# A hybrid attention block on eight cores: the first stage in another order

## The edit

- VectorE: the two scaled halves of `ownh` are made one step earlier and one step later among the gates' steps, `tri_l` gets a semaphore of its own (`tri_ready`), and the product with the triangle waits for that and no longer for `scan_set`, which comes with the last step of `setup_scan` (`sel` and `rowm`). The steps of `gate` stand closer together. The first two steps of `setup` (signs and means of weights) come between the steps of `gate` and ahead of `vg`, and no longer between `vg` and the first `am`.
- TensorE: the query and the key product come ahead of the value product, and fewer products on zeros stand ahead of the gates' product; the first step of `setup` comes behind the product with the triangle.
- ScalarE: the wait for the constants stands ahead of the first `by_head` and no longer at the head of the stream; the exponential of the gates stands ahead of that of the query; both exponentials of `before_block` come behind the first two of `decay`, and the next two of `decay` ahead of the first `yT`.
- GpSimd: `xnb` (which now needs only the scan's norm and the centred weights) is made first and `xb` second, with `xb_ready` waited for accordingly.
- The rest of the four strings is reordered in places up to the end of the kernel.

The strings as a whole, and all other lines:

```diff
@@ -92,20 +92,20 @@
 
 
 PE_ORDER = (
-    "hhbhhhhhhhfhhhfkkhkuhhhhfhhhkhhhkfddfuddyskuyysdysmdmyykmdhmsyosomymoyodmskwoswoyowyywxxzxwxtzwaatwzaxxz"
-    "xxaxxvtzxxzaavvvtazeaxxvxaxeaxexvexaxeaxxvtxxvxaxeaxaxaaatxeavxxaxeaxaxaeaxaxaxeaxxaxtvxaxaaxaxavaaatvva"
-    "eaaaeaeaaaevvveeeeee"
+    "hhhbhhhhhfhhfhkhkhhhfuhhhhkkkfddfuddyskyuyysdmsdmhykymshhmhdhoysomdmoyymoskwsowoywyyowxxzxxwztwaatwvzxxa"
+    "zaxxvvxvxtxzexaaztaavexaxexxvxaxaexxeaxxvtxxvxaxeaxaxazaxeataevxaxaxaxeaxaxexaxaxavtxaxxaaaxxaxavaaatvva"
+    "eaaaeaaeaaevvveeeeee"
 )
 ACT_ORDER = (
-    "nvsskskkskkkkspssupsyskbkymsmsmmmyommooossomowowoywwoowwzwxxzaxwxzzwazwzaazxxaaexxaaeaaeeaaxeaxaaaaxxeaa"
-    "aaaaeaeaaaaxzxaaaaaaaxeaxaaaeaaaaaeeeee"
+    "nvssksskkkkkksussppssykbkmymsmmsmosmymoosomoowowoywwoowzwwxxzaawxxwzzaazezxxzaaaxxeaaeaeaaxxeawaaaaexxaa"
+    "aaaeeaazaaaxaxaaaaaaaxexaaaaeaaaaaeeeee"
 )
 DVE_ORDER = (
-    "ncncccccgcgcgcgkgcgkgggggkuuqqgsusqqysysysmymyqqymssosommymoyymssqqwsoowyywyxxxxzwwzxxzxxxxxxzzzexxexxzx"
-    "exxxexxxxxxexxexxxexxxxxxexxxxxxxeeeeeeeee"
+    "ncnccccccgggcgggkggkcgugcugkqqssguqqyyysssmmqysyymqsosommymyosymsqsqwoowyyywxxxxzwwzxxzxxxxxexezzzxxzxxe"
+    "xxxxexxxxxxexxeexxxxxxxxexxxxxxxxeeeeeeeee"
 )
 POOL_ORDER = (
-    "bnpbbpbsnuussmvmmsmosoososwowowtttzwtwzwazttzaaattaaaettattaaeattattaaaae"
+    "nvbbpbsbuupsnsmmmmsosoosowsowowttzwttawawzaazttzttaaeattattaeattaattaaaae"
 )
 
 
@@ -266,6 +266,7 @@
         zeros_ready = sem("zeros_ready")
         set_dve = sem("set_dve")
         scan_set = sem("scan_set")
+        tri_ready = sem("tri_ready")
         sgn_ready = sem("sgn_ready")
         mean_ps = sem("mean_ps")
         wts_ready = sem("wts_ready")
@@ -549,13 +550,13 @@
 
             def norm(_):
                 yield
+                pool.wait_ge(xn_scan, C)
+                pool.wait_ge(wout_ready, 1)
+                pool.tensor_tensor(xnb[:, :, :], xn[:, :, :], row_vector(vec, VEC_BOUT), ALU.add).then_inc(xb_ready, 1)
+                yield
                 pool.wait_ge(x_in, 16)
                 pool.wait_ge(vec_ready, 1)
                 pool.tensor_tensor(xb[:, :, :], x0[:, :, :], row_vector(vec, VEC_LNB), ALU.add).then_inc(xb_ready, 1)
-                yield
-                pool.wait_ge(xn_scan, C)
-                pool.wait_ge(wout_ready, 1)
-                pool.tensor_tensor(xnb[:, :, :], xn[:, :, :], row_vector(vec, VEC_BOUT), ALU.add).then_inc(xb_ready, 1)
 
             def spreads(_):
                 def spread_state(n):
@@ -671,7 +672,6 @@
             act.dma_start(cst[:, :], consts).then_inc(consts_in, 16)
             act.dma_start(cbf[:, :], consts_bf).then_inc(masks_in, 16)
             act.preload_act_table_set("natural_log_exp_and_others")
-            act.wait_ge(consts_in, 16)
 
             def root(mean_var, c, n, done, nth):
 
@@ -757,6 +757,7 @@
                     act.activation(eqk[:, n, :], eqk[:, n, :], ACT.Exp, scale=-1.0).then_inc(elu_exp, 1)
                 for n in range(2):
                     yield
+                    act.wait_ge(consts_in, 16)
                     by_head(act, 0, n)
                 yield
                 act.wait_ge(ktok_ps, 1)
@@ -1001,7 +1002,7 @@
                 mm.then_inc(gates_ps, 1)
                 yield
                 pe.wait_ge(alog_ready, 1)
-                pe.wait_ge(scan_set, 1)
+                pe.wait_ge(tri_ready, 1)
                 for c in range(C):
                     mm = pe.matmul(ps[0:PARTS * QUAD, BK_Y[0], c * LB:(c + 1) * LB],
                                    alogm[:, c, :, :, :].rearrange("p n q k -> p (n q k)"), tri_l[:, :], start=True, stop=True)
@@ -1022,11 +1023,11 @@
                 yield
                 pe.wait_ge(xnt_scan, 1)
                 pe.wait_ge(front_in, 16)
+                pe.matmul(ps[:, BK_Y[1], :], w[:, W_Q:W_Q + D], xnT[:, :], start=True, stop=True).then_inc(qk_ps, 1)
+                yield
+                pe.matmul(ps[:, BK_G, :], w[:, W_K:W_K + D], xnT[:, :], start=True, stop=True).then_inc(qk_ps, 1)
+                yield
                 project(xnT, w[:, W_V:W_V + D], BK_E[0]).then_inc(val_ps, 1)
-                yield
-                pe.matmul(ps[:, BK_Y[1], :], w[:, W_Q:W_Q + D], xnT[:, :], start=True, stop=True).then_inc(qk_ps, 1)
-                yield
-                pe.matmul(ps[:, BK_G, :], w[:, W_K:W_K + D], xnT[:, :], start=True, stop=True).then_inc(qk_ps, 1)
                 yield
                 pe.wait_ge(qk_ready, 2)
                 for c in range(C):
@@ -1256,7 +1257,8 @@
                 yield
                 for q in range(NQ):
                     rows = slice(LB * q, LB * q + LB)
-                    dve.tensor_copy(tri_l[rows, :], tri[rows, rows])
+                    ins = dve.tensor_copy(tri_l[rows, :], tri[rows, rows])
+                ins.then_inc(tri_ready, 1)
                 dve.wait_ge(masks_in, 16)
                 last = slice(PARTS * QUAD, P)
                 corner = ident[last, last]
@@ -1480,11 +1482,12 @@
                 bank = mid_bank(c)
                 yield
                 dve.wait_ge(product_ps[c], OUT_PRODUCT)
-                dve.wait_ge(xb_ready, 2)
+                dve.wait_ge(xb_ready, 1)
                 dve.tensor_tensor(hres[:, c, :], quarter(bank, 1), xnb[:, c, :], ALU.add).then_inc(made[c], 1)
                 yield
                 dve.wait_ge(rstd_ready[c], roots(1))
                 dve.wait_ge(hg_ready[c], 1)
+                dve.wait_ge(xb_ready, 2)
                 dve.scalar_tensor_tensor(x1[:, c, :], hg[:, c, :], rstd[:, c, 1:2], xb[:, c, :],
                                          ALU.mult, ALU.add, accum_out=totals[:, c, 2:3]).then_inc(made[c], 1)
                 yield
```

More of the change, by code:

```diff
@@ L1024, in features @@
                 pe.wait_ge(front_in, 16)
-                project(xnT, w[:, W_V:W_V + D], BK_E[0]).then_inc(val_ps, 1)
-                yield
                 pe.matmul(ps[:, BK_Y[1], :], w[:, W_Q:W_Q + D], xnT[:, :], start=True, stop=True).then_inc(qk_ps, 1)
@@ L1029, in features @@
                 pe.matmul(ps[:, BK_G, :], w[:, W_K:W_K + D], xnT[:, :], start=True, stop=True).then_inc(qk_ps, 1)
+                yield
+                project(xnT, w[:, W_V:W_V + D], BK_E[0]).then_inc(val_ps, 1)
                 yield
```

## The program it belongs to

```python
x = x + deltanet(layernorm(x))       # linear attention, 8 heads of 16, two decays a head
x = x + layernorm(x) @ sign(W).T
x = x + attention(layernorm(x))      # causal, 16 heads of 8, rotary positions, bias on q, k, v
x = x + layernorm(x) @ sign(W).T

# in deltanet, for every token t in turn (q = elu(x Wq)+1, k = elu(x Wk)+1, v = x Wv):
beta_eff = minimum(sigmoid(beta_t) * r, 0.9999)
S = S * beta_eff + g_t * outer(k_t, v_t)
z = z * beta_eff + g_t * k_t
y_t = sum_j softmax(mix_t)_j * (q_t @ S_j) / (q_t @ z_j + 1e-6)
# then: out = y @ Wout.T + bout;  hres = x + out;  layernorm(hres) * ln_g + ln_b
```

## Where the time went without the edit

| | before |
|---|---|
| median of 3 runs | 118.72 us (117.41 to 119.46) |
| the profiled execution, its time | 118.64 us |
| its span, slowest core | 117.0 us (cores: 114.3 to 117.0) |
| TensorE busy | 100.0 us, 85% |
| VectorE busy | 72.2 us, 62% |
| ScalarE busy | 72.2 us, 62% |
| GpSimd busy | 44.4 us, 38% |
| mean granted TensorE clock, slowest core | 0.985 |
| chain that ended last: TensorE, issue, VectorE, ScalarE, DMA | 58%, 12%, 9%, 6%, 5% |

### One profiled run, no edit

One profiled execution on the slowest core, in us unless ns is written; L12 is line 12 of the kernel. 1 busy time (PEld: TensorE's weight loads), 2 busy tenths in 40 slices (PEclk: granted clock), 3 DMA queues, 4 the chain that ended last, 5 costly groups with the idle time before them and its releaser, 6 DMA issues.

```text
span 117.0 us, 3847 instructions; the slowest of 8 cores (114.3 to 117.0 us)
## 1 busy us (share of the span) xinstructions
PE 100.0 (85%) x1198; PEld 66.7 (57%) x1204; DVE 72.2 (62%) x207; ACT 72.2 (62%) x188; POOL 44.4 (38%) x108
## 2 busy tenths in 40 slices
PE   3999966789898699898798879999979999969881
PEld 0646715266775486476466537666547566848531
DVE  4376779996727336953584586798866999021321
ACT  1232297787964534446259756947588989898130
POOL 7700040059752463444533686226230450324200
PEclk9999999999999977999999999999999999999999
DMA  1826998810000000215233124311520000000000
GB/s 38 187 58 206 224 152 168 125 43 0 0 6 3 6 0 3 60 49 158 63 95 126 34 45 108 108 30 39 143 70 0 6 22 6 6 0 6 0 22 22
DMA packets 6815, 7.13 MB, mean 61 GB/s; under 512 B 3851, under 2 KB 5259, under 8 KB 6796
## 3 DMA queue, kind: packets, MB, share of 16 engines
q1 hardware_dynamic: 6506, 6.64, 24.1%
q10 hardware_dynamic: 290, 0.24, 1.0%
HBM read 4.53 MB, written 1.05 MB: 48 GB/s over the span
## 4 chain that ended last, share of the span: by engine, by line
PE 58%; issue 12%; DVE 9%; ACT 6%; DMA 5%; SPq 5%; POOL 2%; DVEq 1%; ACTq 0%; POOLq 0%
PE ps L1181 9%; PE ps L1164 8%; PE ps L1133 7%; PE ps L1129 5%; PE ps L880 4%; DMA qs<-scratch 4%; ACT probs_ring L836 2%; SPq L516 2%; PE ps L1092 2%; PE ps L962 2%; DMA vrow<-vectors 2%; SPq L511 2%; PE ps L1094 2%; POOL rstd L582 1%; PE ps L1209 1%
## 5 line engine op out<-in xcount | busy, mean ns | idle before, releaser
L1532 DVE TENSOR_REDUCE mrow<-ps 128x1 f32<-128x384 f32 (+3 forms) x44 | 26.1, 636 | 6.6 <-PE ps L1133 6.5
L836 ACT ACTIVATE probs_ring<-ps 128x512 f32<-128x512 f32 (+1 forms) x44 | 22.7, 560 | 2.8 <-PE ps L1164 2.6
L1164 PE MATMUL ps<-qs,ks 128*128 128x128 bf16 x160 | 15.0, 219 | 1.9 <-ACT probs_ring L836 1.6
L663 POOL TENSOR_SCALAR_AFFINE_SELECT probs_ring<-probs_ring 128x512 f32<-128x512 f32 x16 | 10.2, 644 | 15.1 <-ACT probs_ring L836 15.0
L1133 PE MATMUL ps<-ks,qs 128*128 128x128 bf16 (+3 forms) x64 | 15.4, 298 | 0.0
L1164 PEld LDWEIGHTS ps<-qs,ks 128*128 128x128 bf16 x160 | 10.7, 97 | 5.9 <-issue 5.1
L1129 PE MATMUL ps<-cbf 128*128 128x128 bf16 (+2 forms) x44 | 10.7, 243 | 2.2 <-DMA qs<-scratch 1.1
L1181 PE MATMUL ps<-probs_ring,va 128*32 128x128 f32 x320 | 11.3, 276 | 0.1
L880 PE MATMUL ps<-heat 128*128 128x512 bf16 x23 | 8.9, 509 | 1.6 <-POOL heat L533 1.5
L824 ACT ACTIVATE qs<-ps 32x512 bf16<-32x512 f32 x16 | 9.0, 585 | 1.8 <-PE ps L1143 1.6
L1181 PEld LDWEIGHTS ps<-probs_ring,va 128*32 128x32 f32 x320 | 8.1, 109 | 1.9 <-issue 1.3
(11 more groups left out here) (210 smaller groups left out, 209.1 us busy)
## 6 DMA issues: line engine op xcount, KB each, us to landing
ks<-scratch SPq DMA_DIRECT2D x12, 96.0 KB
qs<-scratch SPq DMA_DIRECT2D x4, 288.0 KB
qs<-zeros SPq DMA_DIRECT2D x1, 896.0 KB
scratch<-parts SPq DMA_DIRECT2D x24, 32.0 KB, 1.5
cs<-rope SPq DMA_DIRECT2D x2, 256.0 KB
ks<-head_rows SPq DMA_DIRECT2D x1, 512.0 KB
w<-weights SPq DMA_DIRECT2D x1, 384.0 KB, 4.0
ks<-zeros SPq DMA_DIRECT2D x1, 384.0 KB
```

The lines of the kernel that those rows point to most:

```text
L663: pool.affine_select(diagonal, diagonal, [[0, 4], [1, P]], ALU.is_ge, 0.0, base=0, channel_multiplier=-1).then_inc(causal_ready, 1)
L836: act.activation(probs(c, n * m, m), ps[:, score_bank(c, n), 0:m * (c + 1) * P].rearrange("p (m n) -> p m n", m=m), ACT.Exp, scale=SCALE). ...
L1164: mm = pe.matmul(o[:, i, kt, :], ks[:, kt, h, :], qs[:, c, h, :], start=(i == 0 and kt == 0), stop=True, skip_group_check=True)
L1532: dve.tensor_reduce(mrow[:, c, h:h + m], ps[:, bank, 0:m * width].rearrange("p (m k) -> p m k", m=m), AX.X, ALU.max).then_inc(max_done, 1)
```

## On the chip

The kernel now needs 1.5% more time.

The changed kernel takes 119.80 us (median of 4 runs, 119.71 to 120.68), and the kernel before 118.64 us beside it (117.41 to 119.46). The ratio of the compared runs is 1.0149, with a 95% interval of 1.0098 to 1.0199: slower by 1.5%.

A forecast was written before the change was run, and what follows sets the result against it. Bound by a serial chain with VectorE nearly always busy in the first 32 us, by TensorE's work from 57 us; 0.9 - 0.7 - 0.4, about 0.2 us earlier at the middle stage, 0.6 in all: 118.1 us, range 116.2 to 119.8.

The forecast's parts named there:

- The query product first brings `bneg` to about 14.4 us: In the front, the query product directly behind the gates' product was to start `bneg` near 14.4 us, not 15.30.
- The first `am` comes 0.3 us later, at 25.1 us: End of the front: 24.83 - 0.9 (`bneg`) - 0.3 (small gaps filled) + 1.5 (exposed) = 25.1 us.
- The exposed time between the end of `vg` and `am`: From the end of `vg`, about 22.9 us, to the first `am`, an exposed 1.5 us was expected.
- VectorE's total of work up to the first `am` stays the same: In the front, the triangle product's saved wait of 1.94 us was taken as only slack for VectorE, its work unchanged.
- `yT`, the first output's copy, comes 0.8 us later: Behind both exponentials of `before_block` and two of `decay`, `yT` was put at 28.2 instead of 27.36 us.
- The small reorderings behind the front, with the gain at the middle stage, are worth 0.6 us: About 0.2 us earlier at the first tile's middle stage; with small reorderings behind it, 0.6 us gained in all.
- The way to the other side: Late `yT` holds up the second tile's too, its 0.9 us repeating over tiles: about 121.3 us; over 2% slower, chance 0.08.

## Review

### Why the prediction was wrong

**Main cause of the outcome.** The kernel is 1.5% slower because TensorE falls to near the lower level of its clock for some microseconds in the middle stage, on about half the cores (12 of 24 in the compared runs, against 1 of 120 before). That follows from about 1.3 us of idle time that the new order opens near 50 us, when it moves the second tile's value product behind two waits (0.80 and 0.51 us). With five products on zeros in those waits, and the real work in the changed order, the kernel took 118.16 us and not 119.80, and no core of 80 was low; with the same five in an earlier wait it took 120.26 us. With the value product put back it took 118.22 us. In one execution two cores that lost the clock ended 1.34 and 1.91 us behind one that had started alike and kept it.

The low clock alone did not make the slowest core. Those two cores had spans of 115.5 and 116.1 us, below the 117.0 us of the slowest core before. The third low core, with 118.0 us, had also lost 1.83 us in a slow start of TensorE (told below). With the waits filled, three cores had that slow start and kept the clock, and their spans were 116.2 to 116.3 us. The metric takes the slowest of eight cores, so one core with both is enough.

The Trainium skill, page "TensorE: Matmul & The Clock Gate", section "A second HAM failure mode: psum-queue depth-cycling", tells of a kernel in which TensorE "micro-idles between MM groups frequently enough" that its clock swings between the two levels. The trace agrees for one core: the pieces of idle time were 0.80 and 0.52 us, with a product between them, and its clock was 0.57 in the stretch from 53 to 57 us. Another core had the same pieces and kept its clock, at 1.00.

**The query product first brings `bneg` to about 14.4 us: the mechanism right, the size off.** `bneg` is the step of the gates in which VectorE takes up a logarithm made by ScalarE. On core 0 it stood at 12.77 us (before: 14.11 us), 0.24 us of it because the gates' product itself started earlier, at 9.64 and not 9.88 us; on the slowest core it stood at 14.61 us (before, on its slowest: 15.30). The gain depends on the rate of TensorE at the start. The gates' product took 1.90 us on the slowest core and 1.12 on core 0. It took 1.90 us on 11 of 40 cores profiled in five kernels with the new front, and on none of 24 in three with the old one, where 1.42 was the longest. A slow start costs 1.83 us at the first `am` (the first product of the decays with the key-query products), as much as the front gained on a quick core, and it lies on the slowest core: `am` started there at 23.34 us, and at 23.28 to 24.83 us on the eight cores of the kernel before. That the earlier work is what exposes it wasn't tested by itself.

The same page of the Trainium skill says in the section "What's actually happening" that "the default state is throttled, and activity releases the throttle", and calls the number of slow products at a start variable from run to run. The traces agree: the query product, 128x512 in float32, took 1.92 us on one core and 1.02 us on another of one execution.

**The first `am` comes 0.3 us later, at 25.1 us: wrong in sign.** It came at 23.34 us on the slowest core and 21.51 us on core 0, 1.5 and 1.8 us earlier than in the kernel before. The exposed time between the end of `vg` and `am` was priced well: 1.5 us was said, and VectorE waited 1.55 us. What failed was the premise that VectorE's total of work up to the first `am` stays the same. From `bneg` to `am` VectorE was busy for 6.83 us and not 8.66 on core 0, with no work taken out. The old durations held time in which GpSimd's instructions ran beside VectorE's: `sgn`, the signs of the weights, took 1.08 us on the core that was read and ended 0.15 us after GpSimd's `qp`, and the two `alogm` instructions (the logarithms of the decays) took 1.53 us and ended 0.12 us after GpSimd's `xb`. After the change GpSimd runs both elsewhere, and the two take 0.27 and 0.52 us on the slowest core. That it is the overlap and not the new place of `sgn` shows with the old front: on 22 profiled cores with `qp` beside it `sgn` took 0.81 to 1.09 us, on two without it 0.29. How the gain divides between `xb`, `qp` and the order of VectorE's steps was not tested.

**`yT`, the first output's copy, comes 0.8 us later: wrong.** On core 0 it came at 24.32 us and not 25.86. It does stand behind the two pairs of exponentials, but the whole front had moved by more.

**The small reorderings behind the front, with the gain at the middle stage, are worth 0.6 us: the step that decided the outcome.** With the new front alone (all code edits, and the strings up to the first tiles' middle stage) the kernel took 117.94 us beside 118.66, a ratio of 0.9973 (0.9938 to 1.0008). So the front pointed the way that was forecast, by 0.85 us at the end of core 0, but not clear of noise. The rest of the strings took 0.74 us back at full clock, and through the clock 1.6 us (119.80 against 118.16 us with the waits filled). The prediction had no term for the clock, although the page of the kernel before held it: a mean of 0.985 on the slowest core, and 0.7 in two slices of the span that follow one in which TensorE was busy for only 0.6. The reordered strings were read only as an order of waits, and idle time of TensorE was given no price beyond the wait itself. It cost 1.6 us.

**The way to the other side** was named as a late `yT` repeated over the tiles, at 121.3 us. The kernel did get slower, by another way.

What stays open: why the late value product brings the clock down among the new steps (and with the new strings from the middle stage on behind the old front: 120.69 us, 9 low cores of 24), but hardly in the old kernel alone (118.59 us, 5 of 56) with the same two waits. Other idle pieces near by differ between the two strings, such as 1.00 us ahead of the third tile's first middle product after and 0.56 before, but filling that one alone did not help. Why one core keeps its clock and another with the same timeline loses it is not shown either. It is also not shown which steps of the rest cost the 0.74 us at full clock. On core 0 the fourth tile's rotary step starts at 71.09 us after, 70.12 before and 69.12 with the front alone, so the loss is there by 71 us.

### What to carry to other kernels

Read idle time of TensorE in a moved step as a risk to its clock and not only as a gap in the chain: independent work that fills a wait can be worth keeping there even where it is needed much later, and a few products on zeros in the wait recovered the clock here (1.64 us for five of them). It is a risk and not a rule: with the same step moved in the kernel before only 5 of 56 cores were low, and the time was 118.59 us. In a kernel on many cores, look at the list of spans and clocks first, and ask which core has two losses at once. Compare a quick core with a quick one, over several executions: here one pair differed by 0.1 us, and the shortest of all executions by 0.7. And where a VectorE instruction is longer than its work explains, look at what GpSimd ran beside it before counting the duration as work: 1.08 us became 0.27 when nothing did.

### What the runs showed of the hardware

- Behind two idle pieces of 0.80 and 0.52 us, with one product of 0.30 us between them, the clock went to its lower level on some cores from 53 us on (0.57 from 53 to 57 us on core 3), while another core with the same timeline to within 0.1 us kept it (mean clock 1.000).
- Two low cores had two such stretches each: 0.57 and 0.58 from 53 to 57 us, 0.57 and 0.61 from 63 to 67. They lost 1.91 and 1.34 us against a core that started alike. A core with the second stretch alone (0.58) had a mean clock of 0.982.
- At the start TensorE ran at half rate on one core (1.92 us against 1.02 for the same product on another) while the granted clock of the profile stood at 1.00: this column doesn't show the slow start, the durations do.
- Beside a GpSimd `TENSOR_TENSOR` of 1.26 us (128x512, float32) some VectorE instructions ended only when it had ended: `sgn` 0.15 us after it on all 8 cores of the kernel before, with 0.81 to 1.09 us where it takes 0.27 to 0.29 us without it, and the two `alogm` 0.12 us after it on one core, with 1.53 us and not 0.51.
